# The weighted sum of an expert's eight tokens: from eight VectorE multiply-adds to eight TensorE products with scaled identities

## The chip, the core and the metric

The kernel runs on one core of a Trainium2 chip. The metric is the device time of one execution in microseconds (us). The core's engines each run their own stream of instructions: TensorE (PE in the profile, with PEld for the loading of its stationary operand), VectorE (DVE), ScalarE (ACT), GpSimd (POOL) and SyncE (SP), which here only issues DMAs. They meet through semaphores. A matmul writes to PSUM, which has eight banks of 128 partitions by 512 float32.

## The reference, cut to what matters

The input is 32 images of 128 channels and 64 by 64 places (4096 tokens each). Two layers follow each other. Layer 0 is a polynomial convolution and a recurrence over time; layer 1 is a blur and a mixture of 64 experts. Only the mixture is touched:

```python
t = tokens of x (32, 4096, 128);  xn = layernorm(t) over the 128 channels
logits = einsum('bsd,ed->bse', xn, gate_w) + gate_b
probs = softmax(logits, axis=1)                  # over the 4096 tokens of an image
vals, idx = top_k(probs.transpose(0, 2, 1), 8)   # eight tokens for each image and expert
pooled[b, e, :] = sum over k of xn[b, idx[b, e, k], :] * vals[b, e, k]
h = gelu([pooled, 1] @ weight1[e]);  out = [h, 1] @ weight2[e]
outputs[b, idx] += out * vals                    # back to the eight tokens
```

The line `pooled = ...` is what the change computes in another way. The layer norm of a token is (token - mean) * rstd. With w = val * rstd the pooled row is the sum of w * token minus the sum of w * mean, and subtracting the mean over the channels can be done once, after the sum.

## The kernel before

The program has five phases, a to e, in which every engine waits for all others: a and b are layer 0, c is the blur, the gates, the choice of the tokens and the pooling, d the experts' products, e the spreading of their outputs. All edits are in phase c.

Phase c works on pairs of images (16 pairs). A pair has 16 tiles of 128 channels by 512 tokens, the two images' tiles in turn. `pipeline_c` writes the engines' order by hand: for each step c every engine runs its part of `step(r, c, has)`, with fixed distances. In step c, GpSimd computes 1/sqrt(variance + eps) for tiles c-2 and c+5 and adds layer 0's result to tile c+7; TensorE turns tile c-2 and tile c+5, blurs tile c (`L1059`) and in even steps multiplies two tiles by the gates (`L1032`); VectorE takes the moments of tiles c-2 and c+5 (`token_moments`, `L1213` and `L1222`), adds the blur (`L1283`) and in even steps scales the logits (`L1313`); ScalarE scales `blur_in` (`L1093`), copies tokens (`L1101`, `L1111`) and `blur_in` (`L1107`). The loop's body is 32 steps, that is two pairs. The engines' streams are in order, so an instruction that waits holds back everything behind it on its engine.

In the steps m = 0 to 15 that follow a pair's own steps, its tokens are chosen, among the next pair's tiles: the largest eight logits (m = 5), their places (6), exponentials (6), the mask (8 to 12), the gather of the eight token rows for each of 128 (image, expert) partitions by GpSimd (8), the rstd of the chosen tokens (12). The table `SUM_AT, POOLED_AT = 13, 14` puts the pooling: in step 13 VectorE multiplies the weights by the rstd (`L1265`), sums the eight rows of `chosen_rows` (128 partitions by 129, the last element being the token's mean) with one multiply (`L1267`) and seven multiply-adds, each waiting for the one before (`L1271`), and subtracts the mean (`L1275`). At the end of step 14 TensorE turns `pool_out` (`L1068`) into bank 6 (`p_turned`), and VectorE copies the two images' halves into `pooled` (`L1324`). GpSimd's next gather waits until the sum has read `chosen_rows`.

The few lines of the phase that set the meeting points:

```python
TOP_AT, EXP_AT, PLACE_AT, MARK_AT, GATHER_AT, CHOSEN_AT, SUM_AT, POOLED_AT, STORE_AT = 5, 6, 6, 8, 8, 12, 13, 14, 14
def pipeline_c(eng, step):
    pipeline(eng, step, 2 * PT, PT, 7, PT)        # PT = 16 steps a pair, 32 in the loop's body
```

## Time and profile before

| | us |
|---|---|
| median of three timed runs | 5206.05 (5200.95 to 5208.97) |
| the profiled execution, its own time | 5170.72 |
| its span | 5168.9 |
| phase c, about 3090 to 4630 of the span | 1540 |
| VectorE busy in 3090 to 4630 | 1218.57 |
| TensorE busy in 3090 to 4630 | 1098.38 |
| GpSimd busy in 3090 to 4630 | 1103.02 |
| ScalarE busy in 3090 to 4630 | 785.04 |

In the profile, an engine's busy time is that of its computing instructions; time in which it waits is listed as idle, with the instruction that ended the wait. The granted clock (PEclk) is 1.00 where TensorE ran at its full 2.4 GHz and 0.50 where it ran at 1.2 GHz. A plain float32 matmul leaves two records (two for each of the blur's six products in a tile: "x12"), a turning by the identity one. A DVE row with x4 merges four instructions of the same kind in a row. Step 13 of one pair, at 3826 us, is shown in the rows below; the sums of pairs start between 3263.2 and 4625.7.

### The profile page before, as it was taken

How to read it: one execution, taken by the hardware profiler on the slowest of the kernel's cores; microseconds unless marked ns; L12 is line 12 of the kernel's file. 1: busy time of each engine (PE TensorE's matmuls, PEld its weight loads, DVE VectorE, ACT ScalarE, POOL GpSimd, SP SyncE). 2: the span in 40 equal slices, each digit the busy share in tenths (PEclk: the TensorE clock that was granted, in tenths of full speed). 3: DMA queues.
4: the chain of work that ended last, by engine and by line, in shares of the span. 5: the costliest groups of instructions: out<-in, count | busy, mean ns of one | idle time of the engine just before them, and what ended most of it. 6: DMA issues, size and time to landing. Idle time of an engine off the chain costs nothing. (4 is left out here: it accounts for less than half of the span.)

```text
span 5168.9 us, 76836 instructions
## 1 busy us (share of the span) xinstructions
PE 4348.0 (84%) x15697; PEld 2390.1 (46%) x15697; DVE 4088.4 (79%) x12864; ACT 1702.2 (33%) x3755; POOL 2077.1 (40%) x2516
## 2 busy tenths in 40 slices
PE   8999999999999999999969848777776777744777
PEld 4444444444444444444434316555555555522333
DVE  8999999999999999999968647878787888851444
ACT  2222222222222222222217636455554554520000
POOL 3333333333333333333310008777777777730000
PEclk9999999999999999999989968898898988867666
DMA  2333333333333333333349997677676676759899
GB/s 75 109 110 94 109 93 110 92 110 98 104 109 93 108 94 109 93 108 108 95 153 372 399 360 235 218 235 239 221 242 224 225 247 215 233 174 365 351 413 388
DMA packets 497497, 973.39 MB, mean 188 GB/s; under 512 B 111216, under 2 KB 113712, under 8 KB 484848
## 3 DMA queue, kind: packets, MB, share of 16 engines
q1 hardware_dynamic: 492528, 960.58, 55.9%
q0 software_dynamic: 4608, 9.58, 0.7%
q14 instruction: 327, 2.68, 0.2%
q8 instruction: 34, 0.56, 0.1%
HBM read 530.62 MB, written 439.35 MB: 188 GB/s over the span
## 5 line engine op out<-in xcount | busy, mean ns | idle before, releaser
L546 PE MATMUL psum<-basis,herm 128*128 128x512 f32 x4608 | 2147.1, 593 | 0.0
L546 PEld LDWEIGHTS psum<-basis,herm 128*128 128x128 f32 x4608 | 819.8, 191 | 738.0 <-issue 672.0
L702 DVE SCALAR_TENSOR_TENSOR basis<-z,basis 128x512 f32<-128x512 f32 x1792 | 1128.0, 676 | 0.0
L597 ACT ACTIVATE z<-psum 128x512 f32<-128x512 f32 x256 | 153.0, 597 | 1937.2 <-PE psum L532 1937.2
L625 POOL TENSOR_TENSOR rstd<-var_eps,minus_half 128x4 f32<-128x4 f32 x512 | 680.3, 1329 | 40.2
L623 POOL TENSOR_TENSOR var_eps<-moments,eps_t 128x4 f32<-128x4 f32 x256 | 140.9, 550 | 1338.9 <-DVE moments L680 963.5
L1059 PE MATMUL psum<-band,blur_in 128*128 128x320 f32 (+4 forms) x2944 | 667.8, 381 | 0.0
L1059 PEld LDWEIGHTS psum<-band,blur_in 128*128 128x128 f32 x2944 | 545.8, 211 | 114.1 <-issue 23.1
L1093 ACT ACTIVATE blur_in<-blur_in,shift_c,root 128x128 f32<-128x128 f32 x1024 | 421.5, 482 | 452.4 <-POOL shift_c L1153 452.3
L675 DVE BATCH_NORM_STATS2 sub_stats<-psum 128x6 f32<-128x128 f32 x2048 | 452.2, 283 | 2.9 <-PE psum L563 1.7
L1149 POOL TENSOR_TENSOR root<-var_sum,half 128x8 f32<-128x8 f32 (+1 forms) x263 | 424.5, 1614 | 1.8 <-POOL minus_c L1143 0.9
L1165 POOL TENSOR_TENSOR x_ring<-x_ring,y_ring 128x512 f32<-128x512 f32 x256 | 390.5, 1525 | 69.8 <-DMA x_ring<-x_dram 51.1
L1021 PE MATMUL psum<-ident,x_ring 128*128 128x128 f32 x1024 | 187.2, 313 | 269.7 <-POOL x_ring L1165 268.7
L1476 PE MATMUL psum<-prob_in,chosen 64*128 64x512 f32 x512 | 291.8, 850 | 144.3 <-DMA x_in<-x_dram 81.9
L588 ACT ACTIVATE z_tm<-psum,shift,rstd 128x128 f32<-128x128 f32 x1024 | 381.6, 451 | 18.1 <-DVE shift L688 17.8
L822 PE MATMUL psum<-chunk,v_t 128*128 128x512 f32 x624 | 289.3, 624 | 69.8 <-ACT chunk L884 35.3
L1506 DVE TENSOR_TENSOR x_in<-psum,x_in 128x512 f32<-128x512 f32 x256 | 168.3, 688 | 210.1 <-PE psum L1476 208.8
L845 DVE SCALAR_TENSOR_TENSOR chunk<-chunk,norm_a,psum 128x512 f32<-128x512 f32 x316 | 235.1, 747 | 119.4 <-DMA chunk<-wx_dram 47.2
L698 DVE TENSOR_TENSOR basis<-psum,basis 128x512 f32<-128x512 f32 x256 | 176.8, 691 | 127.9 <-ACT basis L599 127.9
L623 POOL TENSOR_TENSOR var_eps<-moments,eps_c 128x4 f32<-128x4 f32 x256 | 140.8, 550 | 321.3 <-DVE moments L680 321.3
L735 DVE TENSOR_TENSOR wx<-psum,rstd_rows 128x512 f32<-128x512 f32 x256 | 263.7, 1030 | 7.7 <-DMA rstd_rows<-rstd_dram 4.8
L1021 PEld LDWEIGHTS psum<-ident,x_ring 128*128 128x128 f32 x1024 | 132.7, 159 | 296.3 <-POOL x_ring L1165 271.5
(139 smaller groups left out, 5252.1 us busy)
## 6 DMA issues: line engine op xcount, KB each, us to landing
chunk<-wx_dram SPq DMA_DIRECT2D x40, 2048.0 KB, 19.7
token_dram<-tokens SPq DMA_DIRECT2D x256, 260.0 KB, 5.0
x_in<-in_x_dram SPq DMA_DIRECT2D x256, 256.0 KB, 3.0
x_dram<-x SPq DMA_DIRECT2D x256, 256.0 KB, 2.0
rstd_rows<-rstd_dram SPq DMA_DIRECT2D x256, 256.0 KB, 3.4
wx_dram<-wx SPq DMA_DIRECT2D x32, 2048.0 KB, 6.6
y_dram<-chunk SPq DMA_DIRECT2D x32, 2048.0 KB, 18.7
x_ring<-x_dram SPq DMA_DIRECT2D x256, 256.0 KB, 4.2
```

The lines of the kernel that those rows point to most:

```text
L546: mm = pe.matmul(p_conv[c % 2][:], herm[:, k, :], basis[:, c % 2, k, :], start=(k == 0), stop=(k == DEG))
L588: ins = act.activation(dst[:, at], src[:, at], func, bias=bias[:, j:j + 1], scale=scale[:, j:j + 1])
L625: pool.tensor_tensor(result, added_eps[:, k, :], minus_half[:], ALU.pow).then_inc(ready, 1)
L675: ins = dve.bn_stats(parts[:, k, j, :], src[:, j * P:(j + 1) * P])
L702: dve.scalar_tensor_tensor(basis[:, k, d, :], z2[:, k, :], float(CENTRE[d]), basis[:, k, d - 2, :], ALU.subtract, ALU.mult).then_inc(basis ...
L822: pe.matmul(banks[k], v_t[:], before, start=True, stop=True).then_inc(product_done[k], 1)
L1021: mm = pe.transpose(bank[:, j * P:(j + 1) * P], src[:, j * P:(j + 1) * P], ident[:])
L1059: mm = pe.matmul(p_blur[c % 2][:, lo - first:hi - first], blur_in[:, n % 8, s % SUB * P:(s % SUB + 1) * P], band_cols[:, lo - s * P + P:hi ...
L1093: ins = act.activation(at, at, ACT.Identity, bias=shift_c[:, (n - 5) % 4, j:j + 1], scale=root[:, (n - 5) % 4, j:j + 1])
L1149: pool.tensor_tensor(root[:, c % 4, lo:hi], var_sum[:, k, lo:hi], half8[:, lo:hi], ALU.pow).then_inc(root_ready, 1)
L1165: pool.tensor_tensor(x_rows, x_rows, y_rows, ALU.add).then_inc(x2_ready, 1)
L1476: pe.matmul(banks[t][:], chosen[half, c, :], prob_in[half, c, t * TOK:(t + 1) * TOK], start=True, stop=True).then_inc(spread, 1)
```

## The change

The eight multiply-adds and the subtraction leave VectorE. In step 13 ScalarE waits for the finished weights and writes eight scaled identities, `weighted[:, k, :] = ident * weight[:, k]`. At the end of step 14 TensorE multiplies the eight blocks of `chosen_rows` (128 by 128, stationary) by them (moving) into one PSUM sum, which comes out turned: channels on the partitions. VectorE copies that sum to `pool_sum` at the end of step 14, TensorE multiplies it by the centring matrix (`centre`) at the end of step 15, which removes the mean, and VectorE copies the halves into `pooled` at the end of step 15 rather than 14. The next gather now waits for TensorE's sum.

```diff
--- before.py
+++ after.py
@@ -310,8 +310,8 @@
         chosen_rows = sb("chosen_rows", [P, 8, ROW], scope=scope_c)
         chosen_var = sb("chosen_var", [P, 8], scope=scope_c)
         chosen_root = sb("chosen_root", [P, 8], scope=scope_c)
-        pool_sum = sb("pool_sum", [P, 2, P + 1], scope=scope_c)
-        pool_out = sb("pool_out", [P, P], scope=scope_c)
+        weighted = sb("weighted", [P, 8, P], scope=scope_c)
+        pool_sum = sb("pool_sum", [P, P], scope=scope_c)
         scope_c.close()
 
         p_x2, p_x3, p_blur, p_gates, p_turned = banks[0:2], banks[2:4], (banks[4], banks[7]), banks[5], banks[6]
@@ -1008,6 +1008,7 @@
             sp.wait_ge(prob_stored, 16 * PAIRS + 16)
 
         def tensor_c(pe):
+            pe.sem_inc(pool_turned, 2)
             pe.wait_ge(c_loaded, 80)
             pe.transpose(banks[0][:, 0:E], gates_raw[:], ident[0:E, 0:E]).then_inc(gates_turned, 1)
             pe.wait_ge(gates_copied, 1)
@@ -1061,11 +1062,20 @@
                                        band_cols[:, lo - s * P + P:hi - s * P + P],
                                        start=(s == reach[0]), stop=(s == reach[-1]), skip_group_check=True)
                     mm.then_inc(blurred, 1)
-                if pair is not None and m == POOLED_AT:
-                    pe.wait_ge(pool_step, 9 * pair + 9)
+                if pair is not None and m == SUM_AT + 1:
+
+                    pe.wait_ge(weight_ready, pair + 1)
+                    if not isinstance(pair, int) or pair:
+                        pe.wait_ge(pool_step, pair)
+                    for k in range(8):
+                        mm = pe.matmul(p_turned[:, 0:P], chosen_rows[:, k, 0:P], weighted[:, k, :], start=(k == 0), stop=(k == 7))
+                    mm.then_inc(pool_turned, 1)
+                if pair is not None and m == SUM_AT + 2:
+
+                    pe.wait_ge(pool_step, pair + 1)
                     if not isinstance(pair, int) or pair:
                         pe.wait_ge(pooled_ready, 2 * pair)
-                    pe.transpose(p_turned[:, 0:P], pool_out[:], ident[:]).then_inc(pool_turned, 1)
+                    pe.matmul(p_turned[:, P:2 * P], centre[:], pool_sum[:], start=True, stop=True).then_inc(pool_turned, 1)
 
             pipeline_c(pe, step)
 
@@ -1112,6 +1122,15 @@
                        .then_inc(tokens_ready, 1)
                 if pair is not None and m == EXP_AT:
                     exponentials(1)
+                if pair is not None and m == SUM_AT:
+
+                    act.wait_ge(weight_scaled, 2 * pair + 2)
+                    if not isinstance(pair, int) or pair:
+                        act.wait_ge(pool_turned, 2 * pair + 1)
+                    act.sem_inc(passed, 1)
+                    for k in range(8):
+                        ins = act.activation(weighted[:, k, :], ident[:], ACT.Copy, scale=weight[:, k:k + 1])
+                    ins.then_inc(weight_ready, 1)
 
             pipeline_c(act, step)
 
@@ -1170,7 +1189,7 @@
                     for k in range(4):
                         alone(pool, token_stored[k], 16 * 4 * (pair + 1))
                     if not isinstance(pair, int) or pair:
-                        alone(pool, pool_step, 9 * pair)
+                        alone(pool, pool_turned, 2 * pair + 1)
                     for k in range(8):
                         pool.indirect_dma_start(
                             out=chosen_rows[:, k, :], out_offset=None, in_=token_dram[(c // PT - 1) % 2][:, :],
@@ -1263,20 +1282,6 @@
                     alone(dve, weight_scaled, 2 * pair + 1)
                     alone(dve, chosen_step, 2 * pair + 2)
                     dve.tensor_tensor(weight[:], weight[:], chosen_root[:], ALU.mult).then_inc(weight_scaled, 1)
-                    alone(dve, weight_scaled, 2 * pair + 2)
-                    dve.tensor_scalar(pool_sum[:, 0, :], chosen_rows[:, 0, 0:P + 1], weight[:, 0:1], None, ALU.mult)\
-                       .then_inc(pool_step, 1)
-                    for k in range(1, 8):
-                        dve.wait_ge(pool_step, 9 * pair + k)
-                        ins = dve.scalar_tensor_tensor(pool_sum[:, k % 2, :], chosen_rows[:, k, 0:P + 1], weight[:, k:k + 1],
-                                                       pool_sum[:, 1 - k % 2, :], ALU.mult, ALU.add)
-                        ins.then_inc(pool_step, 1)
-                    alone(dve, pool_step, 9 * pair + 8)
-                    dve.tensor_scalar(pool_out[:], pool_sum[:, 1, 0:P], pool_sum[:, 1, P:P + 1], None, ALU.subtract)\
-                       .then_inc(pool_step, 1)
-                    dve.wait_ge(pool_step, 9 * pair + 9)
-                    dve.sem_inc(weight_ready, 1)
-
             def step(r, c, has):
                 def add_blur():
                     wait_c(dve, blurred, r, c)
@@ -1315,13 +1320,16 @@
                 pair, m = pair_of(r, c)
                 if pair is not None:
                     select(pair, m, (c // PT - 1) % 2)
-                if pair is not None and m == POOLED_AT:
-                    alone(dve, pool_turned, pair + 1)
+                if pair is not None and m == SUM_AT + 1:
+                    alone(dve, pool_turned, 2 * pair + 3)
+                    dve.tensor_copy(pool_sum[:], p_turned[:, 0:P]).then_inc(pool_step, 1)
+                if pair is not None and m == SUM_AT + 2:
+                    alone(dve, pool_turned, 2 * pair + 4)
                     for img in range(2):
                         b = 2 * pair + img
                         dst = (pooled[:, :, b] if isinstance(pair, int)
                                else pooled[:, :, bass.ds(b, 1)].rearrange("p e b -> p (e b)"))
-                        dve.tensor_copy(dst, p_turned[:, img * E:(img + 1) * E]).then_inc(pooled_ready, 1)
+                        dve.tensor_copy(dst, p_turned[:, P + img * E:P + (img + 1) * E]).then_inc(pooled_ready, 1)
 
             pipeline_c(dve, step)
```

How the order of the instructions moves is shown at two places. First TensorE, the end of step 14 and step 15 of the second pair in the loop's body; `psum` is bank 6 in the rows with `pool_out`, `weighted` and `pool_sum`. Before:

```order
L1059 MATMUL psum<-band,blur_in 128x192
L1065 ISA
L1067 REGISTER_ALU
L1068 MATMUL psum<-ident,pool_out 128x128
L83 REGISTER_ALU
L1040 MATMUL psum<-ident,x_ring 128x128 x4
L83 REGISTER_ALU
L1021 MATMUL psum<-ident,x_ring 128x128 x4
```

Now:

```order
L1060 MATMUL psum<-band,blur_in 128x192
L1067 REGISTER_ALU
L1071 MATMUL psum<-weighted,chosen_rows 128x128 x8
L83 REGISTER_ALU
L1041 MATMUL psum<-ident,x_ring 128x128 x4
L83 REGISTER_ALU
L1022 MATMUL psum<-ident,x_ring 128x128 x4
L1060 MATMUL psum<-band,blur_in 128x128
L1060 MATMUL psum<-band,blur_in 128x256
L1060 MATMUL psum<-band,blur_in 128x320 x2
L1060 MATMUL psum<-band,blur_in 128x192
L1077 REGISTER_ALU
L1078 MATMUL psum<-pool_sum,centre 128x128
```

One turning becomes eight products in the same place, between the blur of step 14 and the turnings of step 15, and a ninth stands behind the blur of step 15. Then VectorE, from step 13's last instructions to the first of step 0 of the next pair, in the steps behind the loop, where the rows are the same but for what has no tile left. Before:

```order
L1283 TENSOR_TENSOR x_ring<-psum,x_ring 128x512
L1265 TENSOR_TENSOR weight<-weight,chosen_root 128x8
L1267 TENSOR_SCALAR pool_sum<-chosen_rows,weight 128x129
L1271 SCALAR_TENSOR_TENSOR pool_sum<-chosen_rows,weight,pool_sum 128x129 x7
L1275 TENSOR_SCALAR pool_out<-pool_sum 128x128
L1213 BN_STATS parts_t<-psum 128x6 x4
L1222 BN_AGGR mom<-parts_t 128x2 x4
L1283 TENSOR_TENSOR x_ring<-psum,x_ring 128x512
L1313 TENSOR_TENSOR logits<-psum,rows_c 128x512
L1324 COPY pooled<-psum 128x64 x2
L1213 BN_STATS parts_t<-psum 128x6 x4
```

Now:

```order
L1288 TENSOR_TENSOR x_ring<-psum,x_ring 128x512
L1284 TENSOR_TENSOR weight<-weight,chosen_root 128x8
L1232 BN_STATS parts_t<-psum 128x6 x4
L1241 BN_AGGR mom<-parts_t 128x2 x4
L1288 TENSOR_TENSOR x_ring<-psum,x_ring 128x512
L1318 TENSOR_TENSOR logits<-psum,rows_c 128x512
L1325 COPY pool_sum<-psum 128x128
L1232 BN_STATS parts_t<-psum 128x6 x4
L1241 BN_AGGR mom<-parts_t 128x2 x4
L1288 TENSOR_TENSOR x_ring<-psum,x_ring 128x512
L1332 COPY pooled<-psum 128x64 x2
```

The nine instructions behind the weights are gone, one copy of the sum stands behind the logits of step 14, and the two copies into `pooled` stand one step later. On ScalarE the eight new instructions stand at the end of step 13, behind the copy of the moments (L1111 before) and ahead of step 14's scaling of `blur_in` (L1093 before).

## Rows read from the trace of the kernel before

**Rows 1.** Busy time in a stretch: columns PE, PEld, DVE, ACT, POOL, clock, DMA, GB/s

```profile
3263.00:4626.00 1363.00, 968.53 (x4852) 729.50 (x4850) 1089.47 (x4415) 689.30 (x1646) 968.72 (x1270) 0.88 0.70 224
```

**Rows 2.** Waits in 3263 to 4626: total us, times, longest

```profile
POOL var_sum L1141 <- DVE mom L1222: 260.5, 111, 6.8
...
PE psum L1068 <- DVE pool_out L1275: 67.1, 15, 5.2
...
DVE x_ring L1283 <- PE psum L1059: 38.6, 29, 2.6
```

**Rows 3.** Timeline of VectorE, steps 13 to 15: start, us, work

```profile
3826.17 0.16 DVE L1265 TENSOR_TENSOR weight<-weight,chosen_root 128x8 f32<-128x8 f32 x1
...
3826.80 3.98 DVE L1271 SCALAR_TENSOR_TENSOR pool_sum<-chosen_rows,weight,pool_sum 128x129 f32<-128x129 f32 x7
3830.93 0.29 DVE L1275 TENSOR_SCALAR pool_out<-pool_sum 128x128 f32<-128x128 f32 x1
3831.36 0.89 DVE L1213 BATCH_NORM_STATS2 parts_t<-psum 128x6 f32<-128x128 f32 x4
...
3835.17 0.39 DVE L1324 COPY pooled<-psum 128x64 f32 x2
3835.43 0.88 DVE L1213 BATCH_NORM_STATS2 parts_t<-psum 128x6 f32<-128x128 f32 x4
...
3838.91 0.88 DVE L1213 BATCH_NORM_STATS2 parts_t<-psum 128x6 f32<-128x128 f32 x4
```

**Rows 4.** Timeline of TensorE, end of step 14 to step 0 (wait in brackets)

```profile
3824.57 2.22 PE L1059 MATMUL psum<-band,blur_in 128*128 128x128 f32 x10
3831.35 0.47 PE L1068 MATMUL psum<-ident,pool_out 128*128 128x128 f32 x1 [4.56 <-DVE pool_out L1275]
3831.61 1.06 PE L1040 MATMUL psum<-ident,x_ring 128*128 128x128 f32 x4
...
3833.32 2.85 PE L1059 MATMUL psum<-band,blur_in 128*128 128x128 f32 x10
3836.10 1.08 PE L1032 MATMUL psum<-x_ring,gates_c 128*64 128x512 f32 x4
3837.11 0.75 PE L1040 MATMUL psum<-ident,x_ring 128*128 128x128 f32 x4
```

**Rows 5.** Timeline of ScalarE, end of step 13 and start of 14

```profile
3824.52 0.20 ACT L1111 ACTIVATE tokens<-mom 128x8 f32<-128x8 f32 x1
3827.63 1.65 ACT L1093 ACTIVATE blur_in<-blur_in,shift_c,root 128x128 f32<-128x128 f32 x4 [2.91 <-POOL shift_c L1153]
```

**Rows 6.** Groups of ScalarE by form: busy us, mean ns, idle before

```profile
L1093 ACT ACTIVATE blur_in<-blur_in,shift_c,root 128x128 f32<-128x128 f32 x1024 | 421.5, 482 | 452.4 <-POOL shift_c L1153 452.3
...
L597 ACT ACTIVATE z<-psum 128x512 f32<-128x512 f32 x256 | 153.0, 597 | 1937.2 <-PE psum L532 1937.2
...
L884 ACT ACTIVATE chunk<-chunk,norm_b,norm_a 128x512 f32<-128x512 f32 x4 | 3.2, 812 | 12.5 <-DMA chunk<-wx_dram 12.5
...
L583 ACT ACTIVATE v_t<-psum 128x128 f32<-128x128 f32 x1 | 0.3, 278 | 3.7 <-PE psum L523 3.7
```

**Rows 7.** TensorE in stretches about the sum: busy, clock, DMA, GB/s

```profile
3826.90:3831.20 4.30, 0.00 (x0) 1.00 0.47 133
3831.30:3834.60 3.30, 3.25 (x13) 0.50 0.15 56
```

**Rows 8.** Timeline of TensorE behind waits elsewhere in the phase

```profile
3376.70 1.72 PE L1032 MATMUL psum<-x_ring,gates_c 128*64 128x512 f32 x4 [2.74 <-DVE logits L1313]
...
3793.16 4.31 PE L1059 MATMUL psum<-band,blur_in 128*128 128x128 f32 x12
...
4048.21 0.66 PE L1021 MATMUL psum<-ident,x_ring 128*128 128x128 f32 x4 [2.19 <-POOL x_ring L1165]
```

**Rows 9.** Timeline of VectorE, the last pair's weights and its copies

```profile
4625.34 0.17 DVE L1265 TENSOR_TENSOR weight<-weight,chosen_root 128x8 f32<-128x8 f32 x1 [9.57 <-POOL chosen_root L1182]
...
4629.79 0.40 DVE L1324 COPY pooled<-psum 128x64 f32<-128x64 f32 x2 [0.68 <-PE psum L1068]
```

## The prediction

> **What bounds the kernel now.** I read first the busy times of the stretch from the first pair's sum to the last's. VectorE is busy 1089 of 1363 us, more than any other engine [rows 1]. The reader is to see there that VectorE leads but is not full: 274 us of its time is idle. Then the waits of the same stretch: GpSimd waits 260.5 us for VectorE's moments, while VectorE waits only 38.6 us for the blur of TensorE [rows 2]. So VectorE sets the pace and the others follow it, with TensorE second, and time taken off VectorE's stream is time off the pair as long as nothing else turns up late. TensorE waits 67.1 us in 15 waits for `pool_out`, some 4.5 us a pair: in step 14 it stands still while VectorE sums [rows 2]. Last, the timelines of the place [rows 3 to 5]. They repeat from pair to pair, and what is worked out for one pair counts 15 times; the sixteenth pair has no tiles beside it and is taken by itself.
>
> **What is removed from VectorE.** The weights are ready at 3826.17 + 0.16 = 3826.33. The multiply, seven multiply-adds (3.98 us together) and the subtraction then run until VectorE takes up step 14 at 3831.36 [rows 3]: 5.0 us a pair. All of it lies on VectorE's stream with no other work beside it on that engine.
>
> **What step 14 of VectorE needs.** It took 3835.17 - 3831.36 = 3.8 us up to the first copy [rows 3]. Its inputs are there: TensorE finished its own step 14 (turnings and blur) at 3824.57 + 2.22 = 3826.79 [rows 4]. Hence VectorE now runs step 14 from 3826.4 to 3830.2 and then stands at the copy of the sum.
>
> **What is added on ScalarE.** It had finished step 13 at 3824.72 and started on step 14 only at 3827.63, so it is free when the weights come [rows 5]. An activation of 128x128 with scale and bias read from a tile takes 482 ns, four of them 1.65 us, so one each 0.39 us. One with neither takes 278 ns. At 512 wide the pair is 812 and 597, so one such operand costs about 0.108 us [rows 6]. The new ones have one: 0.38 us, one each 0.29 us, eight in 7 x 0.29 + 0.38 = 2.4 us. The bounds are 7 x 0.18 + 0.28 = 1.5 us (no operand) and 7 x 0.39 + 0.48 = 3.2 us (two). I take 2.4: ScalarE is done at 3828.8. Step 14's scaling of `blur_in`, queued behind, starts 1.2 us later than before. That is hidden: TensorE wants it two steps on, and ScalarE's next wait before was for VectorE's step 14, which now comes earlier.
>
> The Trainium skill (ScalarE: Activation LUTs, "What ACT_TABLE_LOAD costs") gives an activation with immediate operands 186 ns + 0.833 ns an element, 93 ns more for each operand from a tile, and an overlap of 93 ns from one to the next. By that rule eight take 7 x 0.293 + 0.386 = 2.44 us, an estimate from that page; its value for two operands, 479 ns, agrees with the 482 ns of [rows 6]. By it the sum is that of my middle value, while the dear end of 3.2 us would be ruled out.
>
> **What is added on TensorE.** Eight float32 products of 128 columns, 1024 columns in all. The blur of 1216 columns (128 + 256 + 320 + 320 + 192) took 2.22 us at full clock [rows 4], so 1024 take 1.87, or 1.8 from start to start. The full blur of 1280 columns took 4.31 us at half clock [rows 8], so 3.45, or 3.4. With the hand-over seen before (0.13 us from the end of `pool_out` at 3831.22 to TensorE's start), they start at 3828.9. TensorE has then waited 2.1 us where it waited 4.56. The clock decides the price. It was 1.00 through the 4.3 us of that wait, and 0.50 over the 3.3 us after it [rows 7]. Behind a wait of 2.19 us turnings ran in 0.66 us where they take 1.06 at half rate; behind one of 2.74 us the gates took 1.72 us where they else take 1.08 [rows 4, 8]. So 2.1 us lies at the edge, and I let half of the pairs run at each rate.
>
> At full clock: sum 3828.9 to 3830.7; the turnings of step 15 another 1.0 (half of the 3833.32 - 3831.61 = 1.7 us at half clock, with some overhead), its blur 2.0, the centring product 0.25, the gates of step 0 1.0, its first turning 0.75 [rows 4]. VectorE can begin step 0 at 3835.7. Its own stream: sum seen at 3830.9, copied by 3831.2 (0.3 us, as a 128x128 instruction of its own took 0.29), step 15 after the turning at 3831.5, 3.5 us for the step (3838.91 - 3835.43), 0.3 for the copies: 3835.3 [rows 3]. TensorE is the later one: 3835.7 against 3838.91, a gain of 3.2 us. The centring product itself ends beside VectorE's addition of the blur and is hidden; uncovered it would cost 0.5 us.
>
> At half clock for the eight products, full behind them (half clock lasted 3.3 us before): sum until 3832.3, then the same 5.0 us, 3837.3 to 3837.4: a gain of 1.5 us. So of the 5.0 us taken off, 0.3 go back to the copy and 1.5 to 3.2 to standing for the sum and for TensorE behind it.
>
> **Edits at nothing.** GpSimd's gather waits for TensorE's sum of the pair before, some ten steps earlier: no cost, and nothing is queued behind a late instruction. ScalarE's guard on `weighted` is met likewise. The copies into `pooled` are first read in phase d. SP has no instruction moved; its stores of step 14 go out some 5 us sooner. GpSimd was waiting for VectorE's step 14 moments, so its step 14 moves up by as much and its step 15 with VectorE's: it is not late.
>
> **The last pair.** From its weights (4625.34) to the end of its copies (4629.79 + 0.40) lie 4.85 us, and phase d stands behind [rows 9]. Now: 0.2 + 2.4 + 0.1 + 3.4 (half clock, after the long wait) + 0.2 + 0.4 + 0.6 + 0.4 = 7.7 us. A loss of 2.9.
>
> **Sum.** 7.5 x 3.2 + 7.5 x 1.5 - 2.9 = 32 us off the profiled execution, 5170.7 to 5138. That execution lies 35 us below the median of the runs, 5206.05; the difference is carried over to the median: 5206 - 33 = 5173. Its own range is 15 x 1.5 - 3 = 20 to 15 x 3.2 - 1 = 47 us off, 5159 to 5186.
>
> **Rivals.**
> 1. Everything found at the place is taken back, "no change". ScalarE at 3.2 us puts TensorE's start at 3829.7 and its wait at 2.9 us, so half clock for all: start of step 0 at 3838.1, 0.8 us a pair, 15 x 0.8 - 3.7 = 8 us, 5198. For it: both prices are at their bound in a single step. Or VectorE meets other waits later. Against: its waits for the blur are 38.6 us in 29 places, not at the sum [rows 2].
> 2. Slower: TensorE's clock stays at half not for the eight products alone but until step 0. The blur at 4.31 us shows a stretch where it was so [rows 8]. From 3829.7: 3.4 + 1.7 + 3.7 + 0.5 + 2.0 + 1.1 = 12.4, step 0 at 3842.1, VectorE 3.2 us later than 3838.91, 15 x 3.2 = 48 us more: 5254. It decides from the point where the blur of step 15 takes over 3 us and VectorE waits for it. Against: after its 4.56 us wait the clock was back before the gates of 3836.10, which took 1.08 [rows 4].
> 3. Full clock in all pairs: 47 us off, 5159. For it: the wait of 2.19 us [rows 8].
>
> On the third bears the Trainium skill (TensorE: Matmul & The Clock Gate, "Part 4: PE-mode transpose"): turnings do not count as busy for the clock as plain products do. The nine new ones are plain, so by that rule the clock would hold better than behind the turnings of [rows 8], and the sum would be 47 rather than 32 us. The row with the gates at 1.72 us speaks against it: those were plain products too, and at half rate.
>
> **Chances.** Forecast 0.47, full clock 0.2, no change 0.19, slower 0.1, and 0.04 for something else that makes it slower. A difference of 0.2%, about 10 us, is what a measurement of this kernel can tell. The forecast and the full clock are faster (0.67 together), "no change" holds 0.19, slower 0.14. The range reaches from 5152, a little past the full clock, to 5206, which takes in "no change" and leaves out the slower ones.
>
> **What would show it.** Right: VectorE's step 14 directly behind the weights; a wait of 0.7 to 2.4 us on VectorE at the copy of the sum; TensorE's wait for `weighted` near 2.1 us; ScalarE's eight in 2.4 us; pairs 1.5 to 3.2 us nearer to each other. Wrong: eight activations over 3 us, a blur of step 15 over 3 us, or a VectorE wait at the copy above 3 us. The forecast would fall as a whole if the pairs' distance stayed with VectorE less busy: then another engine or a transfer sets it.

## The result, and the profile after

The changed kernel took 5126.2 us in the median of four runs (5122.2 to 5130.4), the kernel before 5203.5 (5196.2 to 5209.0): ratio 0.985, with a 95% interval of 0.9835 to 0.987. In a later comparison on another occasion it was 5115.8 against 5172.5, ratio 0.990 (0.988 to 0.991). So it is faster by 57 to 77 us. The forecast was 33, with 5152 as the range's lower end. Between the two profiled executions the difference is 46 us (5170.7 to 5124.5), close to the 47 of the prediction's rival of full clock. The other 31 us of the first comparison lie between the kernel before's profiled execution and its timed ones.

The busy time from the first pair's weights to the last's, in the changed kernel (columns as in [rows 1]):

```profile
3265.10:4575.00 1309.90, 966.97 (x5108) 737.60 (x5106) 1030.79 (x4293) 719.37 (x1766) 972.27 (x1270) 0.89 0.75 234
```

Against [rows 1] the stretch is 53 us shorter and VectorE's busy time 59 us less, TensorE's the same within 2 us, although it has eight products more in a pair. Everything else in the execution sums to the rest: 2.2 us more before the first weights (3262.85 against 3265.09), 3.3 more for the last pair, 0.7 behind it; -52.5 + 2.2 + 3.3 + 0.7 = -46.3.

The place of the sum in the pair of [rows 3 to 5], VectorE first (start, us, work, idle before in brackets):

```profile
3808.35 0.15 DVE L1284 TENSOR_TENSOR weight<-weight,chosen_root 128x8 f32<-128x8 f32 x1
3808.43 0.88 DVE L1232 BATCH_NORM_STATS2 parts_t<-psum 128x6 f32<-128x128 f32 x4
...
3813.40 0.29 DVE L1325 COPY pool_sum<-psum 128x128 f32<-128x128 f32 x1 [1.09 <-PE psum L1071]
3813.76 0.89 DVE L1232 BATCH_NORM_STATS2 parts_t<-psum 128x6 f32<-128x128 f32 x4
...
3818.17 0.89 DVE L1232 BATCH_NORM_STATS2 parts_t<-psum 128x6 f32<-128x128 f32 x4 [0.81 <-PE psum L1041]
```

Step 14 starts 0.08 us after the weights, where it started 5.2 us after them in [rows 3]. VectorE stands 1.09 us at the copy of the sum and 0.81 us for the first turning of step 0. TensorE and ScalarE at the same place, and the granted clock there (columns as in [rows 7]):

```profile
3811.20 2.05 PE L1071 MATMUL psum<-weighted,chosen_rows 128*128 128x128 f32 x16 [2.22 <-ACT weighted L1132]
3813.08 0.64 PE L1041 MATMUL psum<-ident,x_ring 128*128 128x128 f32 x4
...
3816.06 0.38 PE L1078 MATMUL psum<-pool_sum,centre 128*128 128x128 f32 x2
3816.37 1.08 PE L1033 MATMUL psum<-x_ring,gates_c 128*64 128x512 f32 x4
```

```profile
3808.70 2.44 ACT L1132 ACTIVATE weighted<-ident,weight 128x128 f32<-128x128 f32 x8 [1.80 <-DVE weight L1284]
```

```profile
3809.00:3811.10 2.10, 0.00 (x0) 1.00 0.41 131
3811.20:3813.30 2.10, 2.10 (x18) 1.00 0.28 59
```

TensorE waits 2.22 us instead of the 4.56 of [rows 4] and comes back at full clock, where [rows 7] has 0.50. The sum, the turnings, the blur and the centring follow in 5.2 us. The waits of the phase that answer to [rows 2], and the ones for the logits' rows:

```profile
POOL var_sum L1160 <- DVE mom L1241: 212.3, 101, 6.8
...
PE psum L1071 <- ACT weighted L1132: 66.4, 16, 32.9
...
DVE x_ring L1288 <- PE psum L1060: 43.6, 32, 2.6
...
DVE logits L1318 <- issue: 34.2, 14, 6.0
DVE logits L1318 <- DMA rows_c<-root_dram: 31.8, 19, 5.3
DVE pool_sum L1325 <- PE psum L1071: 24.8, 16, 6.6
```

In the kernel before the two rows for the logits are larger by 21 us together:

```profile
DVE logits L1313 <- issue: 53.3, 16, 7.2
...
DVE logits L1313 <- DMA rows_c<-root_dram: 34.0, 20, 5.4
```

The 21 us are not at the place of the sum at all; the prediction had no term for them. They are read from one execution of each kernel: in the changed kernel's second profile, further below, the same waits are 47.7 us instead of 66.0.

Cut into parts, a pair's time in both kernels is as follows. The parts are the mean distances of VectorE's blur additions over 13 pairs, from the weights on, read from its timeline; the pairs of the loop's body differ in kind, since the loop's end falls into every second one.

| part of a pair, us | before | changed | difference |
|---|---|---|---|
| weights to the addition of step 0, first kind / second | 15.4 / 19.9 | 12.7 / 17.5 | -2.7 / -2.4 |
| steps 1 to 5 | 25.5 / 23.2 | 24.2 / 21.3 | -1.3 / -1.9 |
| steps 6 to 9 | 22.7 / 23.9 | 23.5 / 24.3 | +0.8 / +0.4 |
| step 10 | 8.2 / 8.2 | 8.3 / 8.2 | 0 |
| steps 11 and 12 | 13.5 / 13.9 | 13.5 / 14.1 | 0 / +0.2 |
| step 13 | 6.1 / 6.1 | 6.1 / 6.1 | 0 |

A part named by steps here runs from one addition to the next, and the scaling of the logits stands behind the addition. The logits' waits that the expectations below put in "steps 3, 5 and 7" are therefore those of the logits of steps 2, 4 and 6.

Taken one by one, VectorE's waits changed as follows. In the first kind those of the logits of step 2 fall from 1.6 to 0.5 us a pair, and those of step 6 grow from 0.9 to 1.6. In the second kind those of step 4 fall from 2.7 to 0.5. Over the 14 pairs that have all parts, the place of the sum brings 36 us, steps 1 to 5 bring 24, and steps 6 to 9 take back 8.

### The profile page after: what moved, and what is told of

Same layout as the page of the kernel before. It is cut to its first block and busy times, and to the rows that moved or that the text cites. A ratio compares the mean times of both kernels' runs of the same rounds, so it can differ in the third digit from the quotient of the medians.

```text
span 5122.6 us, 77282 instructions
## 1 busy us (share of the span) xinstructions
PE 4349.1 (85%) x15969; PEld 2402.9 (47%) x15969; DVE 4026.2 (79%) x12736; ACT 1733.7 (34%) x3883; POOL 2081.0 (41%) x2516
## 5 line engine op out<-in xcount | busy, mean ns | idle before, releaser
L1060 PE MATMUL psum<-band,blur_in 128*128 128x320 f32 (+4 forms) x2944 | 656.2, 376 | 0.0
L1060 PEld LDWEIGHTS psum<-band,blur_in 128*128 128x128 f32 x2944 | 535.1, 207 | 111.2 <-issue 21.2
L1484 PEld LDWEIGHTS psum<-prob_in,chosen 64*128 64x128 f32 x512 | 123.9, 270 | 310.6 <-issue 293.0
```

The lines of the kernel that those rows point to most:

```text
L1060: mm = pe.matmul(p_blur[c % 2][:, lo - first:hi - first], blur_in[:, n % 8, s % SUB * P:(s % SUB + 1) * P], band_cols[:, lo - s * P + P:hi ...
L1484: pe.matmul(banks[t][:], chosen[half, c, :], prob_in[half, c, t * TOK:(t + 1) * TOK], start=True, stop=True).then_inc(spread, 1)
```

## The experiments

**The kernel before, once more.** No edit.

> The kernel before, unchanged, profiled and timed once more. In its first profile it took 5170.7 us, in its timed runs 5196 to 5209; the changed kernel took 5124.5 and 5122 to 5130. Theory one (the sum's place explains only what the profiles show, 46 us, and the other 31 us are a property of the kernel before that its first profiled execution missed): the profile now lies near 5200 too, and shows where pairs take longer than in the first. Theory two (executions of this kernel fall on either side by chance): profile and timed runs scatter between 5170 and 5210 with nothing between. Theory three (the profiler's presence shortens it): the profile is at 5171 again and the timed runs at 5203.

Median 5193.9 us of ten runs, 5176.8 to 5207.8, beside 5194.4 for the kernel before itself (ratio 0.9998, 0.998 to 1.001). Its profiled execution took 5207.8. So the first profile, at 5170.7, is quick beside all of these, and the times fill the whole range rather than two values: theory two in its direction, but without a gap in the middle. Another reading stays open. On two later occasions, on other chips, the same kernel took 5168.8 and 5172.5 us in the median, so 5170.7 is an ordinary time there, and on which chip the first profile was taken is not on record. From the first weights to the last the second profile has 1385.8 us in place of 1362.5, and of these 23 us, 15 lie in steps 11 and 12. They take 13.4 to 13.8 us in most pairs and mostly 16.7 to 17.1 in some; I call those over 15 us long pairs. The first profile has one pair over 15 among 13, this one five. In a long one (GpSimd first, then TensorE):

```profile
3342.73 2.71 POOL L1149 TENSOR_TENSOR root<-var_sum,half 128x8 f32<-128x8 f32 x1
```

```profile
3347.26 1.11 PE L1021 MATMUL psum<-ident,x_ring 128*128 128x128 f32 x4 [9.11 <-POOL x_ring L1165]
3348.17 4.54 PE L1059 MATMUL psum<-band,blur_in 128*128 128x128 f32 x12
```

and in a common one of the first profile:

```profile
3806.80 1.67 POOL L1149 TENSOR_TENSOR root<-var_sum,half 128x8 f32<-128x8 f32 x1
```

```profile
3810.38 1.12 PE L1021 MATMUL psum<-ident,x_ring 128*128 128x128 f32 x4 [8.04 <-POOL x_ring L1165]
3811.29 3.79 PE L1059 MATMUL psum<-band,blur_in 128*128 128x128 f32 x12
```

GpSimd's first power behind the gather takes 1.04 us longer, TensorE waits as much longer for the addition behind it, and its blur then runs at half clock for longer (4.54 against 3.79 us). VectorE waits for both in step 11 and for what follows in step 12: about 3.4 us. Two of the five long pairs have such a power; in the other three one of the gather's instructions on GpSimd takes 1.9 to 2.0 us in place of 0.94.

**ScalarE made slower at the sum.**

```diff
-ins = act.activation(weighted[:, k, :], ident[:], ACT.Copy, scale=weight[:, k:k + 1])
+ins = act.activation(weighted[:, k, :], ident[:], ACT.Identity, bias=zero_col[:], scale=weight[:, k:k + 1])
```

> The changed kernel with ScalarE's eight activations as Identity with scale and a bias of zeros, both read from tiles, instead of Copy with the scale alone. Each should take 482 ns and start 0.39 us apart, eight 3.2 us in place of 2.4: TensorE waits 3.0 us in place of 2.2. Theory one (the edge of the clock lies between 2.2 and 2.7 us of wait): the eight products fall to half clock, 3.4 us in place of 1.8 to 2.0, and a pair takes 0.8 + 1.5 = 2.3 us more, 15 x 2.3 = 35 us: 5161. Theory two (the clock does not follow this wait): only ScalarE's 0.8 us a pair, 12 us: 5138.

5127.4 us (5122.7 to 5129.3), as the changed kernel's 5126. The changed kernel was not timed on this occasion. Beside the kernel before, the ratio is 0.987 (0.985 to 0.989) against its 0.985 (0.9835 to 0.987), so that 10 us more, theory two's 12, are not ruled out; theory one's 35 are. At the place everything went as theory one says but for the moment of the fall:

```profile
3813.32 2.77 PE L1072 MATMUL psum<-weighted,chosen_rows 128*128 128x128 f32 x16 [2.96 <-ACT weighted L1133]
3815.88 1.06 PE L1042 MATMUL psum<-ident,x_ring 128*128 128x128 f32 x4
```

The activations took 478 ns each, TensorE waited 2.96 us, and the clock fell in the course of the products (2.5 to 2.8 us in all 15 pairs) and left the turnings at half rate. From the weights to the addition of step 0 a pair took 14.8 and 19.0 us, 1.5 to 2.1 more than the changed kernel. And yet the profiled stretch from the first weights to the last is as long as the changed kernel's (1310.6 and 1310.0 us): steps 1 to 5 took 21.7 and 20.7 us, 2.5 and 0.6 less. Both theories priced the place and handed the price on; the pair took it back in the waits for the logits' rows, which fall from 66.0 to 44.2 us:

```profile
DVE logits L1320 <- DMA rows_c<-root_dram: 30.2, 15, 5.0
...
DVE logits L1320 <- issue: 14.0, 9, 2.7
```

Part of this fall is scatter, as the 47.7 us of the changed kernel's second profile show. What stands clear of it is the wait of step 4 in the first kind, 3.4 and 3.1 us in the changed kernel's two profiles and 1.6 here.

**The kernel before, turning one step later.**

```diff
-..., SUM_AT, POOLED_AT, STORE_AT = 5, 6, 6, 8, 8, 12, 13, 14, 14
+..., SUM_AT, POOLED_AT, STORE_AT = 5, 6, 6, 8, 8, 12, 13, 15, 14
```

> The kernel before with POOLED_AT = 15 instead of 14: TensorE turns pool_out at the end of step 15, VectorE copies it there. TensorE's wait of 4.56 us and the half clock behind it go away; VectorE's stream keeps its nine instructions. Theory one (VectorE's stream alone sets the pair): no change against before, within 8 us. Theory two (TensorE's standing still and its half clock were part of what the pair cost): faster by up to 15 x 1.9 = 28 us.

5200.9 against 5194.4, ratio 1.0015 (1.0003 to 1.003): within theory one's 8 us. But the edit did not take the standing still away as expected, it moved it. TensorE, no longer held in step 14, now stands ahead of the gates of step 0 until VectorE has scaled the logits, and in 11 of 14 pairs for 3.35 to 3.43 us, with half clock behind. One of the 11, then one of the other three:

```profile
3843.73 1.98 PE L1032 MATMUL psum<-x_ring,gates_c 128*64 128x512 f32 x4 [3.35 <-DVE logits L1313]
...
4038.96 1.08 PE L1032 MATMUL psum<-x_ring,gates_c 128*64 128x512 f32 x4 [1.96 <-DVE logits L1313]
```

The time of the whole run is therefore no test of theory two, but this second pair is one: the gates behind its wait take 1.08 us, full rate, and from the weights to the addition of step 0 it takes 15.1 us, where the kernel before takes 15.4 and five of the seven pairs of this kind here take 16.1 or 16.2. TensorE's part at the place is thus some 0.3 us a pair and not 1.9. The trace of the kernel before says the same: between the weights and the addition of step 0, VectorE waits for TensorE in one pair of 14, for 0.13 us. The gain is not TensorE's.

**No sum at all.** VectorE's nine instructions left out, TensorE turns `chosen_rows[:, 0, 0:P]`.

> The kernel before without the sum: VectorE's nine instructions are left out, nothing takes their place, TensorE turns the first chosen row of each partition instead of the sum, so pooled holds that row. It is the ceiling of what moving the sum can bring. Theory one (all 5.0 us of a pair lie on the path and nothing takes them back): 15 x 5.0 + 4 = 79 us off the kernel before in the profile, that is 33 us below the changed kernel: 5091 to 5093. Theory two (another engine takes over once VectorE is shorter): not more than 10 us below the changed kernel, 5116 or more.

5127.5 us (5113.9 to 5131.9), ratio 0.987 (0.984 to 0.989): the changed kernel's time. Theory two. As the rest of the kernel stands, the changed kernel already has all that taking the sum off VectorE can bring. The place is 2.4 and 3.3 us shorter than the changed kernel's, but steps 1 to 5 are 3.1 and 3.4 longer, the logits' waits grow to 110.8 us, and 6 of 13 pairs take over 15 us in steps 11 and 12:

```profile
DVE logits L1302 <- DMA rows_c<-root_dram: 60.1, 28, 5.3
DVE logits L1302 <- issue: 50.7, 13, 8.6
```

**What the logits of step 2 wait for.** No run of its own: the timelines of these kernels at the same place. The rows of tiles 12 and 13 go from GpSimd's power of step 15 through a store and two loads issued by SyncE to VectorE. Before (GpSimd, SyncE's issues, VectorE):

```profile
3838.80 1.65 POOL L1149 TENSOR_TENSOR root<-var_sum,half 128x8 f32<-128x8 f32 x1
```

```profile
3840.55 0.74 SPq L972 DMA_DIRECT2D root_dram<-root  x1
3847.86 1.11 SPq L983 DMA_DIRECT2D rows_c<-root_dram  x2
```

```profile
3852.08 0.69 DVE L1313 TENSOR_TENSOR logits<-psum,rows_c 128x512 f32<-128x512 f32 x1 [1.72 <-DMA rows_c<-root_dram]
```

and in the changed kernel:

```profile
3816.87 1.65 POOL L1168 TENSOR_TENSOR root<-var_sum,half 128x8 f32<-128x8 f32 x1
```

```profile
3818.61 0.37 SPq L972 DMA_DIRECT2D root_dram<-root  x1
3826.66 1.11 SPq L983 DMA_DIRECT2D rows_c<-root_dram  x2
```

```profile
3830.90 0.69 DVE L1318 TENSOR_TENSOR logits<-psum,rows_c 128x512 f32<-128x512 f32 x1 [1.28 <-DMA rows_c<-root_dram]
```

In the mean of six pairs of the first kind the power of step 15 ends 14.3 us after the weights before and 10.3 in the changed kernel; the logits of step 2 start 25.9 and 22.0 after them. The stretch between is the same, 11.6 and 11.7 us. So in these pairs the chain that binds behind the sum is: moments of step 15, GpSimd, store, load, logits. Its start moved up by 4.0 us, more than VectorE's step 0 (2.9), since the moments of step 15 do not wait for the turning that step 0 waits for. That is 1.1 of the 1.3 us that steps 1 to 5 gain in these pairs: before, VectorE waits at the logits of step 2 in all seven of them, 1.1 to 2.3 us, and in the changed kernel in five of seven, 0.5 to 1.3 us. The equal stretch is no fixed duration of the chip, and the chain does not bind everywhere. In the changed kernel's second profile the mean is 11.1 and one pair of seven waits. Made slower at the sum, the power ends 11.8 after the weights and the logits start at 23.5, 11.7 apart, but no pair waits for the rows there: VectorE's own stream sets that start, and the distance is the same by chance. Without the sum the power ends at 9.2 and the stretch grows to 12.8, with a wait in every pair; of it, 9.3 us lie between SyncE's issue of the store and that of the loads, where the kernel before has 8.0. Why is not shown. In pairs of the second kind, with the loop's end in them, the stretch is 15 to 17 us, only 2.3 of the 3.8 us arrive, and no pair waits at step 2. Their gain lies at the logits of step 4, and what brings it there is not shown.

**The clock kept up behind the gather.**

```diff
+if pair is not None and m == 11:
+    ... pe.wait_ge(pooled_ready, 2 * pair)
+    for _ in range(10):
+        pe.matmul(p_turned[:, 0:384], ident[:], band_cols, start=True, stop=True)
```

It stands on TensorE between the two turnings of step 11, in the kernel before and in the changed one.

> The kernel before with ten added float32 products of 384 columns on TensorE in step 11, which write an unused result into bank 6 while TensorE waits some 8 us for GpSimd's additions behind the gather. They take 0.64 us each at full clock, 6.4 us, and are to keep the clock up until the turnings and the blur of step 11. Theory one (the time from pair to pair beyond VectorE's stream comes from the half clock behind this wait, which holds VectorE up in steps 11 and 12, by 3.4 us more in a pair where GpSimd is 1 us late): the blur of step 11 takes 2.4 us instead of 3.6 to 4.5, a pair 1.4 us less and a long pair some 3 less: 15 x 1.4 + 7 x 2 = 35 us, 5160 against 5194; at least 21. Theory two (GpSimd's lateness alone makes the long pairs, the clock follows and costs nothing): within 8 us of the kernel before.

> The changed kernel with the same ten added products in step 11. It has hardly a long pair, so theory one gives 15 x 1.4 = 21 us off 5126: 5105. Theory two: no change, 5126.

The first: 5156.0 beside 5168.8 for the kernel before, ratio 0.9973 (0.996 to 0.998), 13 us. The second: 5107.0 beside the same 5168.8, ratio 0.9883 (0.987 to 0.990); the changed kernel's own ratios were 0.985 and 0.990, so of this one I can only say that it is not clearly better. The 13 us of the first lie between the theories (at least 21, or at most 8): theory one's size was less than half borne out. Its mechanism shows in the trace of the first, where steps 11 and 12 take 11.9 to 12.0 us in ten of 13 pairs, 1.5 less, and 15.0 in three. One of the ten, then one of the three:

```profile
3430.69 0.66 PE L1021 MATMUL psum<-ident,x_ring 128*128 128x128 f32 x4 [1.43 <-POOL x_ring L1170]
3431.19 2.39 PE L1064 MATMUL psum<-band,blur_in 128*128 128x128 f32 x12
...
3614.84 0.66 PE L1021 MATMUL psum<-ident,x_ring 128*128 128x128 f32 x4 [3.06 <-POOL x_ring L1170]
3615.33 3.87 PE L1064 MATMUL psum<-band,blur_in 128*128 128x128 f32 x12
```

With 1.43 us left to wait behind the added products the clock stays and the blur takes 2.39 us; with 3.06 us it falls at the blur, and the pair is long again. Of the 3 us of this long pair, half is GpSimd's (the turning starts 6.1 us after the addition of step 10 and not 4.7) and half the clock's (the blur takes 1.5 us more). The changed kernel with the added products shows the two apart:

```profile
3599.91 0.66 PE L1022 MATMUL psum<-ident,x_ring 128*128 128x128 f32 x4 [2.78 <-POOL x_ring L1189]
3600.40 2.39 PE L1065 MATMUL psum<-band,blur_in 128*128 128x128 f32 x12
```

Here GpSimd is late by 1.1 us, the clock holds, and steps 11 and 12 take 13.1 us: 1.1 more and not 3. Of the 1.5 us that the ten pairs win, 1.0 is lost at once. Ahead of the next weights VectorE now stands until GpSimd has the rstd of the chosen tokens, a wait that the kernel before has only in its last pair:

```profile
3351.14 0.19 DVE L1270 TENSOR_TENSOR weight<-weight,chosen_root 128x8 f32<-128x8 f32 x1 [0.94 <-POOL chosen_root L1187]
```

In the changed kernel the added products also disturb the sum. In six of 14 pairs its eight products take 3.0 to 3.6 us instead of 2.05, at half clock, although TensorE waits for them no longer than elsewhere:

```profile
3885.01 3.62 PE L1076 MATMUL psum<-weighted,chosen_rows 128*128 128x128 f32 x16 [2.15 <-ACT weighted L1137]
```

```profile
3885.10:3888.40 3.30, 3.30 (x16) 3.30 (x17) 1.01 (x2) 2.99 (x9) 3.22 (x6) 0.51 0.47 143
```

**Half of the sum.** Four rows instead of eight.

```diff
-for k in range(1, 8):
+for k in range(1, 4):
```

> The kernel before with the sum over four of the eight rows: one multiply and three multiply-adds instead of seven, so the output lacks the other four rows' part. It takes 4 x 0.57 = 2.3 us off VectorE's stream in step 13 and leaves all else. Theory one (time on VectorE's stream counts as it stands, and the long pairs come by chance): 15 x 2.3 = 34 us off, 5160. Theory two (a pair's time moves in steps of some 3.4 us, and a shorter stream either wins a step or nothing): all pairs stay at 92.1 and 95.6 us apart (5194) or all fall by one step, 50 us (5144).

5159.9 beside 5168.8, ratio 0.9983 (0.997 to 0.999), 9 us. Theory one expected 34 and theory two nothing or 50. The place is 1.7 us shorter, but steps 11 and 12 take over 15 us in 6 of 13 pairs, 16.1 in the mean of the second kind. Taking time off VectorE does not pay as it stands; what it pays depends on where the pair then meets GpSimd and the clock.

**The sum at the end of step 15, centred once for all pairs.**

```diff
-if pair is not None and m == SUM_AT + 1:      # TensorE's eight products
+if pair is not None and m == SUM_AT + 2:
...
+for q in range(4):                            # behind the phase's steps
+    pe.matmul(banks[4 + q], centre[:], pooled[:, 16 * q:16 * q + 16, :] ..., start=True, stop=True)
```

> The changed kernel with TensorE's eight products at the end of step 15 instead of 14, VectorE copying the sum straight into pooled there, and the centring done once for all pairs at the end of the phase (four products of 512 columns and four copies). VectorE no longer stands 1.1 us for the sum nor 0.8 us for the turning of step 0, and has one copy less (0.3 us). Theory one (what is saved at the sum stays saved): 15 x 2.1 - 6 = 25 us off 5126: 5101. Theory two, for which the kernel without any sum speaks (2.1 us a pair shorter at the place, yet 5127.5): the pair takes it back at its waits for the logits' rows and behind the gather, 5120 to 5132.

5117.9 beside 5168.8, ratio 0.9899 (0.988 to 0.992); the changed kernel beside nearly the same level had 0.9897. Nothing won, as theory two says. The place got shorter by 1.0 and 0.4 us, and 6 of 13 pairs are over 15 us in steps 11 and 12.

**The changed kernel, once more.** No edit.

> The changed kernel, unchanged, beside the kernel before on one chip once more. The kernel before came out at 5203, 5194 and 5169 us in three jobs. Theory one (only the kernel before moves, by the number of its pairs in which TensorE comes back late in steps 11 and 12; the changed kernel has hardly any): the changed kernel is at 5126 plus or minus 5 again, and the difference is what the kernel before shows there, 43 to 78 us. Theory two (chip or occasion move both): the changed kernel moves by as much as the kernel before, and the difference stays near 77 us, the ratio at 0.985.

5115.8 (5111.3 to 5122.0) beside 5172.5 (5161.6 to 5177.2). The kernel before moved by 31 us between the occasions and the changed one by 10. Theory one holds for most of it, theory two for the rest. Which part of the 31 us is long pairs in the timed runs can't be seen, since only profiled executions leave a trace, and the kernel before has none from the two later occasions. That long pairs are the whole of it is doubtful: half of the sum, above, and the kernel before with spread loads, below, have six long pairs of 13 in profiled executions of 5166 and 5151 us. The changed kernel's 10 us are not long pairs either: it has two here and had one, and over 14 pairs it is quicker by 11 us in steps 1 to 5 and by 9 in steps 6 to 9.

**The loads of y_ring spread.**

```diff
-if has(PT - c % PT) and c % PT < IMG_TILES and c >= 0:
-    ... load_y(r, c // PT + 1, c % PT)
+q = c // PT + (2 if c % PT >= 10 else 1);  i = c % PT - 10 if c % PT >= 10 else c % PT + 6
+if has(q * PT - c) and i < 15 and q >= 1:
+    ... for one in ([0, 15] if i == 0 else [i]): load_y(r, q, one // 2, one % 2)
```

In both kernels; the profile had shown where the DMA engines are busy, here before (columns as in [rows 1]; step 14, steps 15 to 3, steps 4 to 9):

```profile
3826.20:3834.00 7.80, 3.24 (x15) 2.87 (x15) 6.81 (x28) 2.66 (x6) 2.79 (x3) 0.82 0.34 103
3834.00:3855.30 21.30, 19.75 (x107) 14.49 (x107) 17.95 (x93) 13.64 (x36) 18.15 (x25) 0.99 0.77 279
3855.30:3889.70 34.40, 23.86 (x120) 18.19 (x120) 28.00 (x102) 20.02 (x46) 23.08 (x32) 0.90 0.91 284
```

> The kernel before with the sixteen loads of y_ring for the next pair spread over steps 10 to 15 and 0 to 8, one a step, in place of two a step in steps 0 to 7, where the DMA engines are 0.91 to 0.94 busy. Theory one (VectorE's waits of 6.3 and 4.5 us a pair for the logits' rows in steps 3, 5 and 7 come from that crowd, and took back or gave part of what was changed at the sum): these waits shrink to less than half, 15 x 3 to 15 x 5 us off, 5110 to 5150 against 5190. Theory two (the rows' round trip is a matter of latency and order, not of traffic): within 10 us of the kernel before.

> The changed kernel with the same spread loads. Its waits in steps 3, 5 and 7 were 5.5 and 2.4 us in the pairs in turn. Theory one: 15 x 2 to 15 x 3.5 us off 5126, 5075 to 5096, and with the crowd gone the difference to before_spread is what the place of the sum itself shows, 2.5 us a pair, 35 to 40 us. Theory two: 5126.

5148.9 and 5088.6 beside 5172.5: ratios 0.9953 (0.994 to 0.997) and 0.9837 (0.982 to 0.985). Against its own kernel the spread brings 24 and 27 us, between the two theories for the first and at the near side of theory one for the second. The logits' waits fall to 47.9 and 34.1 us from 87.3 and 66.0. Those two profiles are from other occasions; against the changed kernel's 47.7 us on this one the fall is 14 us, and 11 us of what is won goes to steps 11 and 12, where five of 13 pairs are long instead of two. But the difference between the two spread kernels is 60 us and not 35 to 40: taking the crowd away did not shrink the change's gain to that of the place. In the profiles 33 us of it lie at the place and 23 in steps 1 to 5, as without the spread, and steps 6 to 9 take nothing back. The crowd of loads was a cost of its own.

**All three edits on the changed kernel**, with twelve added products instead of ten.

> The changed kernel with the eight products at the end of step 15 and the centring once for all pairs, with twelve added products in step 11 that keep the clock up, and with the loads spread. If the three do not take from each other: 5126 - 20 to 50 (spread) - 20 (clock) - 10 to 25 (sum last) = 5030 to 5075. If VectorE's stream or GpSimd's gather is the floor: not under 5085.

5093.2 (5091.3 to 5095.2), ratio 0.9849 (0.983 to 0.987): not under the spread loads alone. The long pairs are gone (11.9 to 12.0 us in 12 of 13), which makes steps 11 and 12 shorter by 40 us over 14 pairs than with the spread loads alone. Of these, 19 are lost in steps 1 to 5, where VectorE waits 2 us a pair for the rows of step 2, and 13 at the wait for the rstd of the chosen tokens. The gains took from each other. The changed kernel with spread loads, at 5088.6, is the quickest that was run.

## Why the prediction was wrong, point by point

- **VectorE's 5.0 us off its stream, step 14 directly behind the weights.** Right: 0.08 us behind them. That TensorE's wait and half clock cost the pair next to nothing is borne out by the turning put one step later, by some 0.3 us in a pair without them.
- **ScalarE's eight activations in 2.4 us.** Right: 2.44. The Trainium skill (ScalarE: Activation LUTs, "What ACT_TABLE_LOAD costs") gives 386 ns for one, an estimate from its figures; the trace has 385.
- **TensorE's wait near 2.1 us, its products 1.8 us at full clock.** Right: 2.22 and 1.88.
- **Half of the pairs at half clock.** Wrong: 14 of 15 took 2.05 us, full rate, and one 2.59, after a wait of 2.82 us. In the sum this term held back 7.5 x 1.7 = 13 us; it is the difference between the forecast and the rival with full clock. The nearest row, full rate behind 2.19 us [rows 8], was the better guide here. The length of the wait alone does not make the edge. Behind 2.96 us the clock fell in every pair of the made-slower run; behind 2.8 us it fell in four cases of 12 in three profiles (the two of the changed kernel and its one with spread loads); and behind 2.15 to 2.22 us it fell in six pairs of 14 with the added products. In the made-slower run it fell under plain products, so they did not hold the clock as the rule quoted in the prediction from the Trainium skill (TensorE: Matmul & The Clock Gate, "Part 4: PE-mode transpose") had let me expect.
- **Step 0 earlier by 3.2 us at full clock.** Nearly right: VectorE takes it up 9.8 us after the weights instead of 12.7, 2.9 us.
- **What is saved at the place is handed on as it stands.** Wrong, and the deepest miss. The sum had no term for the logits' rows, whose chain from the moments of step 15 moved up by 4.0 us: steps 1 to 5 gave 1.3 and 1.9 us more, some 24 us over the pairs, and steps 6 to 9 took back 0.4 to 0.8, some 8. For the first kind the chain is shown; for the second only that the wait at the logits of step 4 shrank. That the same waits swallow a loss is shown by the slower ScalarE, 1.5 to 2.1 us dearer at the place and no longer in the profiled stretch. The range's width from the clock's price at the sum, 15 x 1.7 us, was therefore not a real one.
- **The last pair loses 2.9 us.** Right in kind: from 4.85 to 8.15 us, 3.3.
- **"The difference is carried over to the median."** Wrong, and the largest term, 31 of 77 us. The profiled execution was quicker than any of the runs timed with it. The kernel before scatters from 5162 to 5209 us and its profile had one long pair of 13, another had five; the changed kernel stays within 5111 to 5130. That its timed runs are slower by long pairs fits the one slow profile and isn't shown for the runs themselves; that the first profile came from a quicker chip fits as well. The cause of these 31 us stays open. The prediction named the 35 us gap and asked for no reason.
- **The rivals.** "Full clock in all pairs" had the clock right, but its 47 us beside the profiles' 46 are luck: the place gave 36 us over 14 pairs and not 3.2 a pair, and the logits' waits, which it did not have, made up for it. "TensorE at half clock until step 0" did not come. "Everything taken back" did not come for the change, but is what happened to every further saving at this place (no sum, sum last, all three).

## What to carry to other kernels

Before pricing an edit, follow the values that its place produces to their next meeting point: here the moments that came 4 us sooner fed a round trip through DRAM of 11 to 13 us, which bound three steps later in every second pair and let more arrive than the place had given. When a profile lies far from the timed runs, look for what that execution lacked and where it ran, since a gain may lie there. And leave out the edited work as a whole in one run: it tells at once whether more is to be had at that place, and here it said no.

## What the runs showed of the hardware that I had not expected

- TensorE's clock held through a wait of 2.22 us in pair after pair of the changed kernel and fell during the products behind one of 2.96 us, but it also held behind 2.83 us (full rate, 2.05 us for the eight products, in the changed kernel's second profile) and fell behind 2.15 us (3.62 us, with the added products).
- A GpSimd instruction now and then takes 0.7 to 1.1 us longer than its like: a power 2.71 us instead of 1.65 to 1.67, a gather instruction 1.92 instead of 0.94. Two of them often stood 13.6 to 13.9 us apart, as at 3802.35 and 3815.97 in the first profile. A delay is cheap or costs 3.4 us, by where it falls against the gather; with the clock held it cost 1.1.
- The distances between the pairs' weights keep to few values, in the kernel before 92.0 to 92.1 and 95.4 to 95.6 us for most, in the changed one 88.9 and 91.9 to 92.2, in others also near 99. With the added products they vary more, from 87.0 to 92.2 in the changed kernel. Savings of 1 to 2 us at one place often ended on the same value.
